# A GpSimd subtraction and a GpSimd power in a planned image-mixing kernel, with every engine's order planned anew

## The chip, the core and the metric

The kernel runs on one core of one Trainium2 chip. The metric is the device time of the whole program in microseconds (us), a median over several executions; lower is better. The engines are named as in the profile: PE (matrix products), DVE (VectorE), ACT (ScalarE), POOL (GpSimd) and SP (which here only starts transfers).

## What is computed

The input is a picture-like array `x` of 16 images, 128 rows, 128 columns and 128 channels, in 32-bit floats. It passes through two stages.

Stage one normalises `x` over channels, makes three gates from it by matrix products (forget and input by a sigmoid, delta by a softplus), and applies a 16-step complex recurrence with coefficients `Ar`, `Ai` that depend on the place in the picture:

```python
xn = (x - mean) / sqrt(var + 1e-6)                       # first root, per position
forget_gate = sigmoid(xn @ Wf + bf + 2.0)
input_gate  = sigmoid(xn @ Wi + bi)
delta       = softplus(xn @ Wd + bd) * 0.1
inp = delta * input_gate * (B * xn)                      # complex B
def step(h):
    Ah_r = Ar * h_r - Ai * h_i;  Ah_i = Ar * h_i + Ai * h_r
    return fg_r * Ah_r + inp_r, fg_i * Ah_i + inp_i      # 16 times from h = 0
x1 = x + h
```

Stage two normalises `x1` over channels (the second root) and runs a sigmoid recurrence over all tokens of an image, then adds the result to `x1`. The change leaves stage two alone.

## The kernel before

**Stage one, by picture row.** The function that builds the program (`metaformer`) works on one picture row of all 16 images at a time: 128 partitions (the columns) by 16 images by 128 channels, so a full tile holds 2048 elements in a partition. 128 rows are run, 12 of them to a turn of a hardware loop (`rows`, with the first 12 and the last ones written out).

**The sixteen steps in closed form.** The recurrence is a 2x2 matrix per element applied 16 times, so it is computed by repeated squaring with the trace and the determinant of that matrix. These are tiles with one value for each complex pair, 128x1024 in shape: `TR1` (named `trace1`) and `DT1` (`det1`), then `DT2 = DT1^2`, `TR2`, `HS2` (`half2`), `TR4`, `HS4`, `NN` (`n_coef`), `KK` (the same memory as `det4`) and `K1`. One intermediate result, called e2 here, is `HS2 - 0.25 - DT2`. In listings the final digit of a name is left out, so `half`, `trace` and `det` stand for several tiles, and `rstd_x`/`nmr_x` stand for those of the first root and of the second.

**Who does what in a row.** DVE carries the element-wise chain: products of two 128x1024 tiles in SBUF (`tensor_tensor`, or `scalar_tensor_tensor`, which also takes a constant), eight products that read one operand from PSUM (128x512, `psA` times a gate), and 32 `bn_stats` of 128x128 for the two normalisations. ACT computes sigmoids, squares, exponentials, logarithms and the normalised copies `xn` and `ln_x`. PE makes the gates, turns tiles and adds pairs of tiles (`add_up`, L280). POOL does three 128x1024 products (`TR1` at L456, `DT1` at L458, the product of the forget gates `FPROD` at L477), one power for the second root (`rstd2`, L437, 128x16), and starts the transfers that add one SBUF tile to another (`accum_op=ALU.add`). The first root (`rstd1`) is made by ACT and DVE: logarithm, exponential and square on ACT (L600 to L604) and two small DVE steps (`newton` L837, `rstd1` L857).

**What sets the order.** Every engine runs its instructions in the order written. Within the function `row(r, m)` of each engine, pieces for picture rows `r`, `r-1`, `r-2`, `r-3` (and `r-4` on PE) stand interleaved, in an order written out by a planner beforehand. Semaphores are the only link between the engines: an engine stops at a wait, with everything behind it. `rows` builds one turn after the other.

Of the kernel before, what the change touches and what calls it, by code (L numbers as in the profile page):

```python
# [26 lines left out]
def metaformer(nc, x, gate_w, gate_b, taps, dft, ident_in, ffn_w, ffn_v, gamma, beta, out):  # L27
# [17 lines left out]
    with ExitStack() as whole:  # L45
# [13 lines left out]
        with ExitStack() as ctx:  # L59
# [56 lines left out]
            a_straight = sem("a_straight")  # L116
            ah_sums = sem("ah_sums")
            b_cross = sem("b_cross")
            bx_sums_1 = sem("bx_sums_1")
            bx_sums_2 = sem("bx_sums_2")  # L120
            coef_raw = sem("coef_raw")
            coef_step_0 = sem("coef_step_0")
            coef_step_1 = sem("coef_step_1")
            coef_sums = sem("coef_sums")
# [3 lines left out]
            fah2 = sem("fah2")  # L128
            fah_ready_2 = sem("fah_ready_2")
            forget_prod_ready = sem("forget_prod_ready")  # L130
            forget_summed = sem("forget_summed")
            gain = sem("gain")
            gate_read_1 = sem("gate_read_1")
            gate_read_2 = sem("gate_read_2")
            gate_sums2 = sem("gate_sums2")
# [3 lines left out]
            level1_2 = sem("level1_2")  # L139
            level1_3 = sem("level1_3")  # L140
            level2 = sem("level2")
# [11 lines left out]
            norm_stored = sem("norm_stored")  # L153
            root2_ready = sem("root2_ready")
# [20 lines left out]
            xn = sem("xn")  # L175
            xn_turned0 = sem("xn_turned0")
            xn_turned_1 = sem("xn_turned_1")
            xnt_ready = sem("xnt_ready")
# [5 lines left out]
            LAST_DEPTH = 4  # L184
# [71 lines left out]
            def _(pe):  # L256
# [7 lines left out]
                TURN_READERS = [(xnt_ready, 4, 1, 1), (xnt_ready, 4, 2, 1), (xnt_ready, 4, 3, 1), (coef_raw, 1, 0, 0), (xnt_ready, 4, 0, 0)]  # L264
                GATE_READERS = [(gate_read_1, 10, 1, 1), (gate_read_1, 10, 2, 1), (gate_read_1, 10, 4, 1), (gate_read_1, 10, 5, 1), (gate_read_1, 10, 9, 1), (gate_read_1, 10, 6, 1), (gate_read_1, 10, 7, 1), (gate_read_1, 10, 8, 1), (gate_read_2, 2, 0, 1), (gate_read_2, 2, 1, 1), (gate_read_1, 10, 0, 0), (gate_read_1, 10, 3, 0)]
                ADD_READERS = [(inp_ready, 4, 2, 2), (inp_ready, 4, 3, 2), (fah_ready_2, 3, 0, 2), (fah_ready_2, 3, 1, 2), (fah_ready_2, 3, 2, 2), (fah2, 1, 0, 2), (inp_ready, 4, 0, 1), (inp_ready, 4, 1, 1), (scalar_coef, 2, 0, 2), (scalar_coef, 2, 1, 2)]
# [15 lines left out]

                def add_parts(bank, h, *terms):

                    for t in terms:
                        last = nc.tensor.matmul(psA[bank][:, :, :].rearrange("p a b -> p (a b)"), ident[:, :],
                                                halves(t, h).rearrange("p b c -> p (b c)"), start=t is terms[0], stop=t is terms[-1])
                    return last

                def row(r, m):  # L290
                    if on(r - 2):
                        bank_free(ADD_READERS, 2, 0, r)
                        pe.wait_ge(b_cross, 2 * (r - 2) + 2)
                        add_up(0, 3, PAS[(m - 2) % 2], PBuf).then_inc(bx_sums_2, 1)
                    if on(r - 1):
                        bank_free(TURN_READERS, 1, 0, r)
                        for b in range(4):
                            last = nc.tensor.transpose(psT[:, b, :], XN[:, 4 + b, :], ident[:, :])
                        last.then_inc(xn_turned_1, 1)
                    if on(r - 2):  # L300
                        bank_free(ADD_READERS, 2, 1, r)
                        add_up(1, 2, PAS[(m - 2) % 2], PBuf).then_inc(bx_sums_2, 1)
                    if on(r - 1):
                        bank_free(TURN_READERS, 1, 1, r)
                        for b in range(4):
# [1077 lines left out]
```

## Time and profile before

| what | value |
| --- | --- |
| median of 3 runs | 7336.1 us (7335.76 to 7336.29) |
| the profiled execution | 7335.53 us; its span, first to last instruction, 7333.7 us |
| DVE busy, whole span | 6611.3 us (90%) |
| PE, ACT, POOL busy | 6098.2, 5929.9, 2421.9 us |
| stage one | to about 5850 us of the span |

A row of a timeline reads: start in the span (us), duration (us), engine, line of the kernel, operation, output and inputs, shapes, how many were merged, and in brackets the idle time ahead of it with what ended it. Instructions on one engine overlap a little in the records, so what an instruction costs its engine is the distance from its start to the next one's start.

### The profile page before, as it was taken

How to read it: one execution, taken by the hardware profiler on the slowest of the kernel's cores; microseconds unless marked ns; L12 is line 12 of the kernel's file. 1: busy time of each engine (PE TensorE's matmuls, PEld its weight loads, DVE VectorE, ACT ScalarE, POOL GpSimd, SP SyncE). 2: the span in 40 equal slices, each digit the busy share in tenths (PEclk: the TensorE clock that was granted, in tenths of full speed). 3: DMA queues.
4: the chain of work that ended last, by engine and by line, in shares of the span. 5: the costliest groups of instructions: out<-in, count | busy, mean ns of one | idle time of the engine just before them, and what ended most of it. 6: DMA issues, size and time to landing. Idle time of an engine off the chain costs nothing. (4 is left out here: it accounts for less than half of the span.)

```text
span 7333.7 us, 114417 instructions
## 1 busy us (share of the span) xinstructions
PE 6098.2 (83%) x32270; PEld 4401.6 (60%) x32270; DVE 6611.3 (90%) x14567; ACT 5929.9 (81%) x12025; POOL 2421.9 (33%) x1669
## 2 busy tenths in 40 slices
PE   6888878878878878788878878878888689999997
PEld 4555555555555555555555555555555478888886
DVE  8999999999999999999999999999999856666664
ACT  7889988988989889989888888989899655555553
POOL 2444444444444434444444434444444300000000
PEclk9999988999989989988999988989999899999998
DMA  6777877777778777877877877777777668888886
GB/s 130 169 168 165 168 159 166 167 162 168 165 162 167 165 160 165 168 159 168 167 161 168 168 159 167 165 162 166 167 167 167 142 147 201 203 202 202 201 202 136
DMA packets 1067145, 1232.54 MB, mean 168 GB/s; under 512 B 86608, under 2 KB 902736, under 8 KB 1033808
## 3 DMA queue, kind: packets, MB, share of 16 engines
q0 software_dynamic: 165888, 671.16, 49.3%
q1 hardware_dynamic: 900688, 554.81, 28.7%
q8 instruction: 233, 3.82, 0.2%
q14 instruction: 336, 2.75, 0.1%
HBM read 284.13 MB, written 270.53 MB: 76 GB/s over the span
## 5 line engine op out<-in xcount | busy, mean ns | idle before, releaser
L280 PE MATMUL ps_add<-prod_a,ident 128*128 128x512 f32 x2048 | 1246.0, 694 | 1036.9 <-DVE prod_b L705 1007.4
L280 PEld LDWEIGHTS ps_add<-prod_a,ident 128*128 128x128 f32 x2048 | 386.9, 222 | 1344.2 <-issue 1246.5
L280 PE MATMUL ps_add<-prod_b,ident 128*128 128x512 f32 x2048 | 1165.5, 653 | 0.0
L1201 ACT ACTIVATE y_t<-ps_z,vec 128x256 f32<-128x256 f32 x1056 | 499.3, 473 | 456.9 <-PE ps_z L1135 456.9
L280 PEld LDWEIGHTS ps_add<-prod_b,ident 128*128 128x128 f32 x2048 | 440.3, 215 | 595.2 <-issue 595.2
L1278 DVE TENSOR_TENSOR out_half<-x_block,ps_out 128x512 f32<-128x512 f32 x512 | 351.1, 687 | 484.4 <-PE ps_out L1103 476.6
L477 POOL TENSOR_TENSOR forget_prod<-forget 128x1024 f32<-128x1024 f32 x128 | 340.2, 2658 | 926.6 <-ACT forget L577 926.6
L1107 PE MATMUL ps_z<-ln_t,ws_t 128*128 128x256 f32 x2112 | 628.0, 379 | 1.4 <-ACT ln_t L1180 1.4
L1135 PE MATMUL ps_z<-y_t,v_t 128*128 128x256 f32 x2104 | 627.5, 380 | 0.0
L449 POOL DMA_DIRECT2D x_row<-prod_a x128 | 109.8, 858 | 1490.7 <-DVE prod_a L717 1460.3
L1265 DVE TENSOR_SCALAR ln_block<-x_block,norm 128x128 f32<-128x128 f32 x2112 | 578.1, 341 | 14.7 <-DMA x_block<-x_dram 13.8
L437 POOL TENSOR_TENSOR rstd_x<-var,minus_half 128x16 f32<-128x16 f32 x128 | 483.5, 3777 | 291.3 <-DVE var L701 291.3
L629 ACT ACTIVATE ln_x<-x_row,nmr_x,rstd_x 128x128 f32<-128x128 f32 x1024 | 407.5, 480 | 59.0 <-DVE nmr_x L827 58.1
L1107 PEld LDWEIGHTS ps_z<-ln_t,ws_t 128*128 128x128 f32 x2112 | 401.1, 190 | 56.0 <-ACT ln_t L1180 1.8
L1180 ACT ACTIVATE ln_t<-ps_in 128x512 f32<-128x512 f32 x528 | 301.2, 596 | 149.5 <-PE ps_in L1094 141.7
L634 ACT ACTIVATE ln_x<-x_row,nmr_x,rstd_x 128x128 f32<-128x128 f32 x1024 | 406.1, 479 | 0.0
L456 POOL TENSOR_TENSOR trace<-forget_sum,coef 128x1024 f32<-128x1024 f32 x128 | 343.8, 2686 | 0.0
L1135 PEld LDWEIGHTS ps_z<-y_t,v_t 128*128 128x128 f32 x2104 | 335.4, 191 | 11.8
L458 POOL TENSOR_TENSOR det<-forget_prod,coef 128x1024 f32<-128x1024 f32 x128 | 341.4, 2667 | 0.0
L492 ACT ACTIVATE xn<-x_row,nmr_x,rstd_x 128x128 f32<-128x128 f32 x512 | 211.0, 482 | 157.6 <-DVE prod_b L705 155.3
L1094 PE MATMUL ps_in<-ident,ln_block 128*128 128x128 f32 x2112 | 300.0, 276 | 9.2 <-DVE ln_block L1265 9.0
L1103 PE MATMUL ps_out<-ident,y_t 128*128 128x128 f32 x2048 | 297.4, 273 | 5.3 <-DVE out_half L1278 4.7
(232 smaller groups left out, 18175.1 us busy)
## 6 DMA issues: line engine op xcount, KB each, us to landing
x_block<-x_dram SPq DMA_DIRECT2D x264, 512.0 KB, 5.8
x_row<-in_x_dram SPq DMA_DIRECT2D x256, 512.0 KB, 6.5
soft<-soft_relu POOLq DMA_DIRECT2D x128, 1024.0 KB, 10.1
x_row<-prod_a POOLq DMA_DIRECT2D x256, 512.0 KB, 6.0
x_row<-inp_vec POOLq DMA_DIRECT2D x256, 512.0 KB, 5.4
x_dram<-x_row SPq DMA_DIRECT2D x128, 1024.0 KB, 3.9
out_dram<-out_half SPq DMA_DIRECT2D x1024, 128.0 KB, 3.1
forget_sum<-forget POOLq DMA_DIRECT2D x128, 512.0 KB, 4.6
```

The source lines that it names most:

```text
L280: last = nc.tensor.matmul(psA[bank][:, :, :], ident[:, :], four(t, g), start=t is terms[0], stop=t is terms[-1])
L437: TT(rstd2[:, :], moment[1][5][:, :], minus_half[:, :], ALU.pow).then_inc(root2_ready, 1)
L456: TT(TR1[:, :, :], FSUM[:, :, :], coef[(m - 1) % 2][:, 0, :].unsqueeze(1).broadcast_to([P, NB, H]), ALU.mult).then_inc(trace1_ready, 1)
L458: TT(DT1[:, :, :], FPROD[:, :, :], coef[(m - 1) % 2][:, 3, :].unsqueeze(1).broadcast_to([P, NB, H]), ALU.mult).then_inc(det1_ready, 1)
L477: TT(FPROD[:, :, :], FGS[m % 2][:, 0, :, :], FGS[m % 2][:, 1, :, :], ALU.mult).then_inc(forget_prod_ready, 1)
L629: last = nc.scalar.activation(LNX[:, b, 0:C], X[(m - 3) % 4][:, b, :], ACT.Identity, bias=nmr2[:, b:b + 1], scale=rstd2[:, b:b + 1])
L634: last = nc.scalar.activation(LNX[:, b, 0:C], X[(m - 3) % 4][:, b, :], ACT.Identity, bias=nmr2[:, b:b + 1], scale=rstd2[:, b:b + 1])
L1107: nc.tensor.matmul(psZ[g][t % 2][:, 0:HALF], ws_t[:, :], LNT[n_slot % 2][:, chunks(g), t, :], start=True, stop=False)
L1135: nc.tensor.matmul(psZ[g][t % 2][:, 0:HALF], v_t[:, :], rhs, start=False, stop=True).then_inc(z_ready[g], 1)
L1201: nc.scalar.activation(Y[slot % 2][:, chunks(g), t, :], psZ[g][t % 2][:, 0:HALF].rearrange("p (j b) -> p j b", b=NB), ACT.Sigmoid, bias=ve ...
L1265: last = V.tensor_scalar(LN[slot % 2][:, j, :], XT[slot % 4][:, j, :], NORM[slot % 2][:, j:j + 1], NORM[slot % 2][:, TILES + j:TILES + j + ...
L1278: TT(o, XT[slot % 4][:, 4 * g:4 * g + 4, :], psO[g % 2][:, :, :], ALU.add).then_inc(added, 1)
```

## The change

It makes four edits to stage one, and then plans the order of all engines anew.

1. The first root is made by POOL's power, as the second one is. The three ACT steps and the two small DVE steps go; POOL gains an instruction of 128x16.
2. The subtraction in e2 becomes a POOL instruction on 128x1024: `HS2 = HS2 - DT2`. The constant moves into the product that used e2, so that DVE's two instructions (subtract, then multiply) become one.
3. The product of B and x is computed as it was.
4. The order within `row` is another on DVE, ACT, PE and POOL, and with it the banks' readers, the semaphores and their counts. The last piece on PE now belongs to row `r-3`, not `r-4`, so the written-out end is one row shorter. SP's order is the same.

A DVE instruction of 128x1024 whose two tensor inputs both lie in SBUF is called a two-tile instruction from here on. The core of the diff:

```diff
-                        STT(HS2[:, :, :], HS2[:, :, :], -0.25, DT2[:, :, :], A, S)
...
-                        TT(HS4[:, :, :], HS4[:, :, :], HS2[:, :, :], M).then_inc(level2, 1)
...
+                        TT(HS2[:, :, :], HS2[:, :, :], DT2[:, :, :], ALU.subtract).then_inc(e2_ready, 1)
...
+                        v.wait_ge(e2_ready, r - 2)
+                        STT(HS4[:, :, :], HS2[:, :, :], -0.25, HS4[:, :, :], A, M).then_inc(level2_3, 1)
...
-                        nc.scalar.activation(log_var[:, :], moment[0][5][:, :], ACT.Ln).then_inc(log_done, 1)
...
-                        STT(newton[:, :], moment[0][5][:, :], -0.5, guess_var_sq[:, :], M, M)
...
-                        STT(rstd1[:, :], newton[:, :], 1.5, guess[:, :], A, M).then_inc(rstd1_ready, 1)
...
+                        TT(rstd1[:, :], moment[0][5][:, :], minus_half[:, :], ALU.pow).then_inc(root1_ready, 1)
...
-            LAST_DEPTH = 4
+            LAST_DEPTH = 3
```

The order moves at three places that matter below. The first is DVE's stretch around the POOL product for the trace. Before, POOL's `trace` (it waits for `forget_summed` and coefficients) stands in its queue behind the two transfers that wait for `matrix_part`, and these are what DVE has just made when it comes to the following rows:

```order
L717 TENSOR_TENSOR prod_a<-prod_a,half 128x1024 [waits level1_3]
L718 TENSOR_TENSOR prod_a<-prod_a,half 128x1024
L721 SCALAR_TENSOR_TENSOR in_gate<-soft,in_gate 128x1024 [waits soft_added]
L724 TENSOR_TENSOR inp_vec<-ps_add,in_gate 128x512 [waits gain,bx_sums_1]
L726 TENSOR_TENSOR inp_vec<-ps_add,in_gate 128x512 [waits bx_sums_1]
L730 BN_STATS stats_x<-x_row 128x6 [waits x_loaded]
```

In the changed kernel POOL's `trace` (now L452) waits for `level1`, which DVE raises with `k_coef` (L755), and DVE goes on behind that instruction as follows:

```order
L755 SCALAR_TENSOR_TENSOR k_coef<-trace,half 128x1024 [waits level2_3]
L759 TENSOR_TENSOR prod_b<-xn,coef 128x1024 [waits ah_sums]
L762 TENSOR_TENSOR prod_a<-ps_add,forget 128x512 [waits ah_sums]
L763 TENSOR_TENSOR prod_a<-ps_add,forget 128x512
L766 SCALAR_TENSOR_TENSOR half<-half 128x1024 [waits level1,e1_added]
L767 SCALAR_TENSOR_TENSOR k_coef<-k_coef,det 128x1024
L770 SCALAR_TENSOR_TENSOR mag<-mag_sq 128x64 [waits coef_raw]
L774 SCALAR_TENSOR_TENSOR half<-half,det 128x1024 [waits n2_added,level1]
```

So only two instructions that read PSUM, and none of `bn_stats`, now follow the trigger of `trace`, and two-tile instructions stand on either side of them.

The second place is POOL's queue. Before, one row of it reads (transfers are called DMA):

```order
L437 TENSOR_TENSOR rstd_x<-var,minus_half 128x16 [waits norm_stored,var2_ready]
L441 DMA det<-n_coef 128x1024 [waits level2]
L445 DMA soft<-soft_relu 128x2048 [waits soft_log]
L449 DMA x_row<-prod_a 128x1024 [waits matrix_part]
L452 DMA x_row<-prod_a 128x1024 [waits matrix_part]
L456 TENSOR_TENSOR trace<-forget_sum,coef 128x1024 [waits forget_summed,coef_step_1]
L458 TENSOR_TENSOR det<-forget_prod,coef 128x1024 [waits forget_prod_ready]
```

And in the changed kernel, from the power for the first root (L487) to the product for the trace:

```order
L487 TENSOR_TENSOR rstd_x<-var,minus_half 128x16 [waits xn3,var1_ready]
L490 TENSOR_TENSOR half<-half,det 128x1024 [waits trace2_half_sq]
L493 TENSOR_TENSOR forget_prod<-forget 128x1024 [waits gate_read_1]
L494 DMA forget_sum<-forget 128x1024
L499 TENSOR_TENSOR rstd_x<-var,minus_half 128x16 [waits norm_stored,var2_ready]
L503 DMA soft<-soft_relu 128x2048 [waits soft_log]
L507 DMA det<-n_coef 128x1024 [waits level2_3]
L452 TENSOR_TENSOR trace<-forget_sum,coef 128x1024 [waits level1,forget_summed,coef_step_2]
```

The transfer into `det` has moved behind the larger one into `soft`, and the new subtraction stands between the two powers.

The third place is DVE's stretch behind the variance of the first root (L728 raises `var1_ready`, for which POOL's L487 waits). In the changed kernel it is a run of two-tile instructions up to L854, which reads PSUM:

```order
L728 TENSOR_TENSOR var<-dif_sq,var_half 128x16 [waits norm1_step]
L835 SCALAR_TENSOR_TENSOR inv_mag_eps<-mag_inv_mag,inv_mag 128x64 [waits coef_step_1]
L838 TENSOR_TENSOR prod_a<-xn,coef 128x1024 [waits matrix_added0]
L842 TENSOR_TENSOR prod_a<-xn,coef 128x1024 [waits xn3,matrix_added1]
L845 SCALAR_TENSOR_TENSOR trace<-det,trace 128x1024 [waits trace2_sq]
L849 SCALAR_TENSOR_TENSOR scale<-inv_mag_eps,mag_sig 128x64 [waits mag_sig_ready,coef_step_1]
L852 SCALAR_TENSOR_TENSOR n_coef<-trace,det 128x1024 [waits level2_2]
L854 TENSOR_TENSOR inp_vec<-ps_add,in_gate 128x512 [waits bx_sums2]
```

In the kernel before, the only power (L437) starts behind L701 of the second normalisation, and DVE has a single two-tile instruction (L816) ahead of one that reads PSUM (L818).

## Rows read from the trace of the kernel before

**Rows 1.** The page, busy time of each engine (share of the span) and instructions.
```profile
PE 6098.2 (83%) x32270; PEld 4401.6 (60%) x32270; DVE 6611.3 (90%) x14567; ACT 5929.9 (81%) x12025; POOL 2421.9 (33%) x1669
```
**Rows 2.** Busy time in one stretch: PE, PEld, DVE, ACT, POOL, clock, DMA share, GB/s.
```profile
2000.00:2500.00 500.00, 406.17 (x2048) 272.76 (x2047) 491.38 (x1025) 442.16 (x892) 207.97 (x144) 0.90 0.78 165
```
**Rows 3.** L705's own rows: duration min/median/max, first and last start; its idle time.
```profile
L705 DVE TENSOR_TENSOR prod_b<-xn,coef x128: 1217/1219/1227, 48.4 to 5784.4; 128x1024 f32<-128x1024 f32 x128
...
  issue: 48.7, 8
```
**Rows 4.** DVE's timeline over one picture row, from L705 to L705.
```profile
5696.89 1.22 DVE L705 TENSOR_TENSOR prod_b<-xn,coef 128x1024 f32<-128x1024 f32 x1
...
5737.80 0.17 DVE L837 SCALAR_TENSOR_TENSOR newton<-var,guess_var_sq 128x16 f32<-128x16 f32 x1
5737.89 1.22 DVE L840 SCALAR_TENSOR_TENSOR k_coef<-trace,half 128x1024 f32<-128x1024 f32 x1
5739.02 0.22 DVE L843 TENSOR_TENSOR mag<-mag,inv_mag 128x64 f32<-128x64 f32 x1
...
5741.22 0.17 DVE L857 SCALAR_TENSOR_TENSOR rstd_x<-newton,guess 128x16 f32<-128x16 f32 x1
5741.43 0.17 DVE L859 SCALAR_TENSOR_TENSOR nmr_x<-mean_sum,rstd_x 128x16 f32<-128x16 f32 x1
5741.52 1.22 DVE L705 TENSOR_TENSOR prod_b<-xn,coef 128x1024 f32<-128x1024 f32 x1
```
**Rows 5.** DVE's timeline from L721 to L740, then POOL's over the same time.
```profile
2035.64 1.22 DVE L721 SCALAR_TENSOR_TENSOR in_gate<-soft,in_gate 128x1024 f32<-128x1024 f32 x1
2036.96 0.69 DVE L724 TENSOR_TENSOR inp_vec<-ps_add,in_gate 128x512 f32<-128x512 f32 x1
2037.57 0.68 DVE L726 TENSOR_TENSOR inp_vec<-ps_add,in_gate 128x512 f32<-128x512 f32 x1
...
2041.27 1.70 DVE L740 TENSOR_TENSOR prod_a<-inp_vec,coef 128x1024 f32<-128x1024 f32 x1
...
2036.87 2.70 POOL L456 TENSOR_TENSOR trace<-forget_sum,coef 128x1024 f32<-128x1024 f32 x1
2039.20 2.68 POOL L458 TENSOR_TENSOR det<-forget_prod,coef 128x1024 f32<-128x1024 f32 x1
```
**Rows 6.** DVE's L789 and POOL's product L477, in two picture rows.
```profile
2010.57 1.22 DVE L789 SCALAR_TENSOR_TENSOR trace<-det,trace 128x1024 f32<-128x1024 f32 x1
...
2010.93 3.08 POOL L477 TENSOR_TENSOR forget_prod<-forget 128x1024 f32<-128x1024 f32 x1 [6.30 <-ACT forget L577]
...
5590.02 1.22 DVE L789 SCALAR_TENSOR_TENSOR trace<-det,trace 128x1024 f32<-128x1024 f32 x1
...
5590.73 2.74 POOL L477 TENSOR_TENSOR forget_prod<-forget 128x1024 f32<-128x1024 f32 x1 [5.98 <-ACT forget L577]
```
**Rows 7.** DVE's instructions around POOL's power L437, then the power.
```profile
2017.78 0.18 DVE L701 TENSOR_TENSOR var<-dif_sq,var_half 128x16 f32<-128x16 f32 x1
2017.88 1.22 DVE L816 SCALAR_TENSOR_TENSOR det<-trace,half 128x1024 f32<-128x1024 f32 x1
...
2019.63 1.21 DVE L820 SCALAR_TENSOR_TENSOR det<-det 128x1024 f32<-128x1024 f32 x1
...
2018.12 3.78 POOL L437 TENSOR_TENSOR rstd_x<-var,minus_half 128x16 f32<-128x16 f32 x1 [2.41 <-DVE var L701]
```
**Rows 8.** The page, transfers: queue, count, KB each, median us from issue to landing.
```profile
soft<-soft_relu POOLq DMA_DIRECT2D x128, 1024.0 KB, 10.1
...
forget_sum<-forget POOLq DMA_DIRECT2D x128, 512.0 KB, 4.6
...
half<-det POOLq DMA_DIRECT2D x128, 512.0 KB, 6.5
det<-n_coef POOLq DMA_DIRECT2D x128, 512.0 KB, 4.7
```
**Rows 9.** PE's waits from 1900 to 4000 us: total, times, longest.
```profile
PE ps_add L280 <- DVE prod_b L705: 367.0, 46, 14.1
```

More of the change, by code:

```diff
@@ L336, in row @@
                     if on(r - 1):
+                        bank_free(GATE_READERS, 4, 0, r)
+                        for b in range(4):
+                            last = nc.tensor.matmul(psG[:, 0, b * C:(b + 1) * C], XNT[:, 12 + b, :], wg[:, 2 * C:3 * C], start=True, stop=True)
+                        last.then_inc(gate_sums_1, 1)
+                        bank_free(GATE_READERS, 4, 1, r)
+                        for b in range(4):
+                            last = nc.tensor.matmul(psG[:, 1, b * C:(b + 1) * C], XNT[:, 8 + b, :], wg[:, 0 * C:1 * C], start=True, stop=True)
@@ new lines, in row @@
+                        last
+                        bank_free(GATE_READERS, 4, 2, r)
+                        for b in range(4):
+                            last = nc.tensor.matmul(psG[:, 2, b * C:(b + 1) * C], XNT[:, 4 + b, :], wg[:, 0 * C:1 * C], start=True, stop=True)
+                        last.then_inc(gate_sums_1, 1)
+                    if on(r - 2):
+                        bank_free(ADD_READERS, 2, 0, r)
+                        add_up(0, 2, PAS[(m - 2) % 2], PBuf).then_inc(bx_sums2, 1)
@@ new lines, in row @@
+                    if on(r):
+                        bank_free(TURN_READERS, 1, 4, r)
+                        pe.wait_ge(xn3, r + 1)
+                        for b in range(4):
+                            last = nc.tensor.transpose(psT[:, b, :], XN[:, 12 + b, :], ident[:, :])
+                        last.then_inc(xn_turned, 1)
+                    if on(r - 1):
+                        bank_free(ADD_READERS, 2, 9, r)
+                        pe.wait_ge(a_cross, 2 * (r - 1) + 1)
+                        add_up(1, 0, PAS[(m - 1) % 2], PBuf)
@@ L586, in row @@
+                    if on(r - 3):
+                        for b in range(1 * HB, 2 * HB):
+                            last = nc.scalar.activation(LNX[:, b, 0:C], X[(m - 3) % 4][:, b, :], ACT.Identity, bias=nmr2[:, b:b + 1], scale=rstd2[:, b:b + 1])
+                        last.then_inc(lnx_ready, 1)
+                    if on(r):
+                        if from_row(r, 1):
+                            act.wait_ge(coef_step_2, 3 * (r - 1) + 3)
                         act.wait_ge(coef_sums, r + 1)
@@ L734, in row @@
                             last = V.bn_stats(stats1[:, b, :], X[m % 4][:, b, :])
-                        for b in range(0, 4):
-                            last = V.bn_stats(stats1[:, b, :], X[m % 4][:, b, :])
                         last.then_inc(stats1_ready, 1)
@@ new lines, in row @@
+                        TT(pairs(four(PAS[(m - 2) % 2], 0)), pairs(psA[1][:, :, :]), FGS[(m - 2) % 2][:, :, 0:4, :].rearrange("p k b c -> p b k c"), M).then_inc(fah_ready_2, 1)
+                    if on(r - 3):
+                        v.wait_ge(x1_ready0, 16 * (r - 2))
+                        for b in range(0, 4):
+                            last = V.bn_stats(stats2[:, b, :], X[(m - 3) % 4][:, b, :])
+                        for b in range(4, 8):
+                            last = V.bn_stats(stats2[:, b, :], X[(m - 3) % 4][:, b, :])
```

678 lines of the change are left out of this document (332 added, 346 removed).

## The prediction, as put on record before the changed kernel ran

> **What bounds the kernel now.** I read the busy times first. DVE is busy for 90% of the span, ACT for 81%, PE for 83%, POOL for 33% [rows 1]. In a stretch of stage one DVE is busy for 491.38 of 500 us, ACT for 442.16, PE for 406.17, POOL for 207.97 [rows 2]. So stage one goes at DVE's speed, and what an edit is worth is what it takes off DVE's queue, plus the waits that it puts in.
>
> Next I read one picture row on DVE. From L705 to the next L705 it takes 5741.52 - 5696.89 = 44.63 us, and its instructions follow one another without idle time [rows 4]. L705 runs 128 times, from 48.4 to 5784.4 us; idle time ahead of it is 48.7 us in all, in 8 places, at the turns of the hardware loop [rows 3]. I leave that alone: both kernels take 12 rows to a turn.
>
> Being busy is not the same as working. L740 lasts 1.70 us, where a two-tile instruction lasts 1.22 and costs the queue 1.13 (L840 to L843) [rows 4, 5]. POOL's L458 runs beside it until 2041.88, and L740 ends at 2042.97, 1.09 us behind it [rows 5]. The other way round, L477 starts in the middle of DVE's L789: it ends at 2014.01 in one row and at 5593.47 in another, 2.22 us behind L789's end both times (2011.79 and 5591.24, to a hundredth), and so takes 3.08 or 2.74 us [rows 6]. A two-tile instruction on DVE and a POOL product shut each other out, and whoever came first finishes. L724 and L726, which read one operand from PSUM, run at 0.69 and 0.68 us beside L456 and are not held up, nor are the `bn_stats` between them and L740 [rows 5].
>
> The Trainium skill has this as a rule (SBUF — State Buffer, Who interferes with whom): a DVE instruction with two SBUF inputs and a GpSimd instruction that reads SBUF block one another for the whole instruction, and the order of issue decides who waits. The trace agrees, with the 1.09 and 2.22 us just named.
>
> **The change on DVE, per picture row.**
> - One two-tile instruction goes (e2 and its product become one): -1.13 [rows 4].
> - `newton` goes: -0.09 (L837 to L840). `rstd1` goes: -0.21 (L857 to L859) [rows 4].
> - The new order has no POOL product beside L740's successor, L806. POOL's `det` (L462) waits in its queue for the transfer behind L781, as L456 does now behind that of L718, which ends 0.09 us into L721: L456 starts 2036.87 - 2035.73 = 1.14 us behind it [rows 5]. The two PSUM reads and sixteen `bn_stats` that follow L781 take 2041.27 - 2036.96 = 4.31 us [rows 5], and POOL needs 1.14 + 2.68 = 3.82. So the 1.70 - 1.22 = 0.48 of L740 goes: -0.48.
> - L724 follows L721, on whose result it waits, by 1.32 us, not 1.13 [rows 5]. In the new order other instructions stand between: -0.19.
>
> Without anything new a row would be 44.63 - 2.10 = 42.53 us.
>
> **What it adds: POOL's instructions beside DVE.** I placed each against the order of DVE.
> - *The product for the trace, L452.* L755 triggers it. Let L755 end at 0. L759, two-tile, has started at -0.09 and ends at 1.13. POOL starts 0.16 us after its trigger, as L437 after L701 (2017.96 to 2018.12) [rows 7], finds L759 reading, and ends 2.22 us behind it [rows 6], at 3.35. DVE covers this with only L762 and L763: they take it from 1.05 to 2.27 (0.61 each [rows 5]). L766 is a two-tile instruction; free, it would end at 2.27 + 1.22 = 3.49; shut out, it ends at 3.35 + 1.09 = 4.44 [rows 5]. Cost: +0.95, in every row. This is the new wait that takes back the most.
> - *The subtraction, L490, and `FPROD`, L493.* They run one behind the other at 2.33 us distance (L456 to L458) [rows 5]. L490 comes behind the first power, which I expect to end about when DVE is at L852. POOL then waits for L852's end, and needs 2.22 + 2.33 = 4.55 us. DVE's cover is L854, L855, sixteen `bn_stats` and L870: 4.31 + 0.61 = 4.92 us [rows 5, 6]. Cost nothing; the margin is 0.37 us. If it is gone, the small two-input steps of the second moments wait next.
> - *The two powers, L487 and L499.* No row shows a power that starts inside a run of two-tile instructions. L437 starts 0.24 us behind L816's start, ends at 2021.90, 2.80 us behind L816's end (2019.10), and yet L820, which starts at 2019.63, runs its normal 1.21 us [rows 7]. So a power waits for its turn, reads, and lets go within 0.53 us. It costs DVE between 0 and 0.53 us, twice a row: 0 to 1.06. I take 0.15 each, +0.30, nearer to 0, because the tile is 128x16, 64 times smaller than the product that holds DVE for its whole length.
> - With POOL getting its turn at the first gap, the second power ends 2.80 us behind L876's end, and L884, which waits for it, comes three two-tile instructions behind L876: 3 x 1.13 = 3.39 us. Cost nothing, margin 0.6.
>
> **What it adds elsewhere.** ACT loses the logarithm, exponential and square of 128x16. It is idle for (500 - 442.16)/500 x 44.63 = 5.2 us of a row [rows 2], and would still be idle for some 3 us of a row that is 2 us shorter; I cost its new order at nothing. If that is wrong, `trace2_sq` (for L845) is late first. PE waits 367.0/46 = 8.0 us in a row for L705 [rows 9]: room enough.
>
> **The sum.** 42.53 + 0.95 + 0.30 = 43.78 us, 0.85 less than now. 125 of 128 picture rows are full on DVE, those at the ends partly: 125 x 0.85 = 106 us. The profiled execution took 7335.5 us (span 7333.7), the median is 7336.1. So 7336.1 - 106 = **7230 us**. The bounds of the unknown cost: with powers at nothing, 1.15 a row, 7192; with 1.06, 0.09 a row, 7325.
>
> **Rivals.**
> 1. *Nothing new shuts DVE out* (POOL's product starts late enough or yields): 2.10 x 125 = 262 us, 7074. For it: POOL is busy for only 42% of the stretch [rows 2]. Against: rows 5 and 6 show both sides blocking, and nothing lets POOL's L452 start later than its trigger. Half of it, with some other stall gone, gives some 7130.
> 2. *A late transfer or a late ACT takes the place of what goes.* The transfer into `det`, L507, on which L774 waits, now follows the 1024 KB into `soft`, L503. In one queue the second of two transfers lands later (`half<-det` 6.5 against 4.6 for `forget_sum`, issued just ahead, same size); `soft` takes 10.1 behind `det`'s 4.7 [rows 8]. If it takes 10.1 alone, and 2.5 more for `det`, that is 12.6 us behind the row's end, and DVE reaches L774 about 12.2 us into it: 0.4 us a row, 7280. From 0.85 us on there is no gain; two such waits would give 7340 to 7400. For it: every edge between the engines is new. Against: ACT's and PE's idle time, and a smaller `soft` time when it starts on an empty queue.
> 3. *POOL does not get its turn* (slower). If DVE's next two-tile instruction goes ahead of a POOL instruction that is waiting, L487 waits through L838, L842, L845, L849 and L852, 3 x 1.13 + 0.13 = 3.5 us more. `FPROD` then reaches the second moments, is passed over through L876 to L881, and only gets in when DVE stops at L884; the power L499 stands behind it. DVE waits 2.22 + 2.80 = 5.0 us there. The row becomes 43.5 + 5.0 = 48.5, 3.9 more than now: 7820. It decides as soon as DVE waits more than 0.9 us at L884. No row tells who goes first when both stand ready: behind L789 and L816 DVE's next instruction is one that doesn't compete [rows 6, 7]. The skill's rule by order of issue, named above, would give POOL its turn.
>
> **Chances.** The forecast, 7190 to 7290: 0.54. Rival 1 and what lies between: 0.14. Rival 2: 0.22, about a third of it still faster. Rival 3: 0.07. Else, slower by a stall that I don't see: 0.03. A difference of 0.2% (15 us) is about what can be told from none. Faster by more: 0.54 + 0.14 + 0.07 = 0.75. Within: 0.08. Slower: 0.17. The range, 7110 to 7345, reaches halfway to rival 1 and takes in the powers at their dearest and most of rival 2; it leaves out rival 3.
>
> **What would show it.** In the profile after: L766 at about 2.2 us instead of 1.22, L452 about 3.2 us long, ending 2.2 behind L759. L838 or L842, and L878, a little longer than 1.22. L806 at 1.22. L490 ending 2.2 us behind L852, and L493 ending ahead of the second moments. No idle time ahead of L884, L774 and L845. L743 to L743 at 43.8 us. I am wrong if L766 is at 1.22 (then the time is near rival 1's), or if DVE stands idle ahead of L774, L845 or L884, or if L487 ends 2.8 us behind L852 rather than L838.

## The result, and the profile after

The changed kernel takes 7217.5 us (median of 3 runs, 7215.73 to 7218.55), where the one before takes 7336.1 (7335.76 to 7336.29). The ratio is 0.9838, with a 95% interval of 0.9824 to 0.9852. That is 118.6 us less; 106 were forecast, and the forecast time was 7230. The profiled execution took 7215.7 us, and its span is 7213.9.

The page of the profile after, its busy times (to be read beside [rows 1]):

```profile
PE 6157.3 (85%) x32270; PEld 4453.6 (62%) x32270; DVE 6494.4 (90%) x14183; ACT 5854.8 (81%) x11639; POOL 3388.2 (47%) x1925
```

DVE has 384 instructions fewer (three kinds, 128 of each) and is busy for 116.9 us less, almost what the kernel gained. POOL has 256 more and is busy for 966.3 us more. The same stretch of stage one as in [rows 2], columns as there:

```profile
2000.00:2500.00 500.00, 421.11 (x2110) 284.81 (x2109) 490.62 (x1011) 446.24 (x876) 299.05 (x171) 0.93 0.78 168
```

DVE is still the engine without idle time: 490.62 of 500 us, as before (491.38). POOL went from 208 to 299.

Next, where the gain lies. `gram`, DVE's last instruction of stage one, tells it. These are its own rows in the kernel before (L864) and after (L889); the two times behind the durations are its first and last start.

```profile
L864 DVE COPY gram<-ps_gram x1: 295/295/295, 5857.0 to 5857.0; 128x129 f32<-128x129 f32 x1
```

```profile
L889 DVE COPY gram<-ps_gram x1: 293/293/293, 5738.3 to 5738.3; 128x129 f32<-128x129 f32 x1
```

It starts 118.7 us earlier, so stage one made the whole difference, and stage two none. Now the row period. The product that was L705 is L743:

```profile
L743 DVE TENSOR_TENSOR prod_b<-xn,coef x128: 1208/1215/1223, 37.9 to 5658.7; 128x1024 f32<-128x1024 f32 x128
```

The median distance of its 128 starts is 43.59 us; between those of L705 it was 44.65. So a row is 1.06 us shorter (forecast: 0.85). Over 127 rows that is 134.8 us, but from first to last start there are only 115.2 us less (5736.0 to 5620.8). 19.6 us are given back in rows that are longer than the median: at the turns of the loop, and at both ends. Two experiments with a longer loop body come back to this.

The rows on which the forecast rested most are those around POOL's product for the trace, DVE first, then POOL:

```profile
3005.87 1.22 DVE L759 TENSOR_TENSOR prod_b<-xn,coef 128x1024 f32<-128x1024 f32 x1
3007.00 0.68 DVE L762 TENSOR_TENSOR prod_a<-ps_add,forget 128x512 f32<-128x512 f32 x1
3007.60 0.68 DVE L763 TENSOR_TENSOR prod_a<-ps_add,forget 128x512 f32<-128x512 f32 x1
3008.20 2.18 DVE L766 SCALAR_TENSOR_TENSOR half<-half 128x1024 f32<-128x1024 f32 x1
3010.31 1.21 DVE L767 SCALAR_TENSOR_TENSOR k_coef<-k_coef,det 128x1024 f32<-128x1024 f32 x1
```

```profile
3006.03 3.27 POOL L452 TENSOR_TENSOR trace<-forget_sum,coef 128x1024 f32<-128x1024 f32 x1 [3.63 <-DVE k_coef L755]
```

L759 has the turn and ends at 3007.09. POOL's L452, which starts at 3006.03, ends at 3009.30, that is 2.21 us behind it. L762 and L763 read PSUM and aren't held up; L766 lasts 2.18 us and ends 1.08 behind L452. It costs its queue 3010.31 - 3008.20 = 2.11 us, 0.98 more than the 1.13 of a free one.

The other place is the two powers and the subtraction, from L838 on:

```profile
3028.10 1.22 DVE L838 TENSOR_TENSOR prod_a<-xn,coef 128x1024 f32<-128x1024 f32 x1
3029.23 1.24 DVE L842 TENSOR_TENSOR prod_a<-xn,coef 128x1024 f32<-128x1024 f32 x1
3030.40 1.21 DVE L845 SCALAR_TENSOR_TENSOR trace<-det,trace 128x1024 f32<-128x1024 f32 x1
3031.53 0.21 DVE L849 SCALAR_TENSOR_TENSOR scale<-inv_mag_eps,mag_sig 128x64 f32<-128x64 f32 x1
3031.67 1.21 DVE L852 SCALAR_TENSOR_TENSOR n_coef<-trace,det 128x1024 f32<-128x1024 f32 x1
```

```profile
3028.12 3.99 POOL L487 TENSOR_TENSOR rstd_x<-var,minus_half 128x16 f32<-128x16 f32 x1 [0.38 <-DVE var L728]
3032.09 3.01 POOL L490 TENSOR_TENSOR half<-half,det 128x1024 f32<-128x1024 f32 x1
3035.07 2.35 POOL L493 TENSOR_TENSOR forget_prod<-forget 128x1024 f32<-128x1024 f32 x1
```

L487 ends at 3032.11, 2.79 us behind L838's end (3029.32), so POOL got its turn between L838 and L842. L842 to L845 is 1.17 us instead of 1.13: the power costs DVE 0.04. L490 ends at 3035.10, 2.22 us behind L852's end (3032.88), and L493 ends at 3037.42, ahead of the second moments (3037.69).

DVE's waits from 1900 to 4000 us (total, times, longest), in the kernel before and then after:

```profile
DVE prod_b L705 <- issue: 24.3, 4, 6.2
```

```profile
DVE inp_vec L854 <- PE ps_add L283: 22.6, 4, 6.0
DVE coef L733 <- issue: 9.6, 4, 2.5
DVE half L774 <- DMA det<-n_coef: 1.5, 2, 1.2
DVE in_gate L822 <- ACT in_gate L550: 0.8, 4, 0.2
```

In that stretch the loop turns four times. Ahead of L705 a turn used to cost DVE 6.1 us. Now DVE waits 2.4 us at its own turn and then 5.6 us for PE, which turns too. The late transfer of rival 2 shows up twice, with 1.5 us in all. The large transfer ahead of it, `soft`, takes 7.1 us to land, where it took 10.1 [rows 8]:

```profile
soft<-soft_relu POOLq DMA_DIRECT2D x128, 1024.0 KB, 7.1
```

### The profile page after: what moved, and what is told of

Same layout as the page of the kernel before. It is cut to its first block and busy times, and to the rows that moved or that the text cites. A ratio compares the mean times of both kernels' runs of the same rounds, so it can differ in the third digit from the quotient of the medians.

```text
span 7213.9 us, 114284 instructions
## 1 busy us (share of the span) xinstructions
PE 6157.3 (85%) x32270; PEld 4453.6 (62%) x32270; DVE 6494.4 (90%) x14183; ACT 5854.8 (81%) x11639; POOL 3388.2 (47%) x1925
## 5 line engine op out<-in xcount | busy, mean ns | idle before, releaser
L283 PE MATMUL ps_add<-prod_a,ident 128*128 128x512 f32 x2048 | 1277.3, 710 | 874.2 <-DVE prod_b L879 620.9
L283 PE MATMUL ps_add<-prod_b,ident 128*128 128x512 f32 x2048 | 1183.5, 663 | 0.0
L452 POOL TENSOR_TENSOR trace<-forget_sum,coef 128x1024 f32<-128x1024 f32 x128 | 415.2, 3244 | 457.4 <-DVE k_coef L755 457.4
L1290 DVE TENSOR_SCALAR ln_block<-x_block,norm 128x128 f32<-128x128 f32 x2112 | 578.2, 344 | 13.9 <-DMA x_block<-x_dram 9.8
L487 POOL TENSOR_TENSOR rstd_x<-var,minus_half 128x16 f32<-128x16 f32 x128 | 508.8, 3975 | 76.4 <-DVE var L728 76.2
L499 POOL TENSOR_TENSOR rstd_x<-var,minus_half 128x16 f32<-128x16 f32 x128 | 482.5, 3769 | 81.9 <-DVE var L728 81.9
L490 POOL TENSOR_TENSOR half<-half,det 128x1024 f32<-128x1024 f32 x128 | 379.4, 2964 | 39.8 <-ACT half L578 39.8
L493 POOL TENSOR_TENSOR forget_prod<-forget 128x1024 f32<-128x1024 f32 x128 | 301.5, 2356 | 7.3 <-ACT forget L587 7.2
```

The costliest lines, as they stand in the source:

```text
L283: last = nc.tensor.matmul(psA[bank][:, :, :], ident[:, :], four(t, g), start=t is terms[0], stop=t is terms[-1])
L452: TT(TR1[:, :, :], FSUM[:, :, :], coef[(m - 2) % 2][:, 0, :].unsqueeze(1).broadcast_to([P, NB, H]), ALU.mult).then_inc(trace1_ready, 1)
L487: TT(rstd1[:, :], moment[0][5][:, :], minus_half[:, :], ALU.pow).then_inc(root1_ready, 1)
L490: TT(HS2[:, :, :], HS2[:, :, :], DT2[:, :, :], ALU.subtract).then_inc(e2_ready, 1)
L499: TT(rstd2[:, :], moment[1][5][:, :], minus_half[:, :], ALU.pow).then_inc(root2_ready, 1)
L1290: last = V.tensor_scalar(LN[slot % 2][:, j, :], XT[slot % 4][:, j, :], NORM[slot % 2][:, j:j + 1], NORM[slot % 2][:, TILES + j:TILES + j + ...
```

## The experiments

Four kernels first: one halves the new stall, three put the edits into the old order.

**Half of the trace product.** In the rows of the loop (108 of 128), POOL's L452 is done on half of its tile; the other half is left out.

```diff
-TT(TR1[:, :, :], FSUM[:, :, :], ...)
+TT(halves(TR1, 0), halves(FSUM, 0), ...)
```

Expected: 

> The changed kernel, with POOL's first trace product (L452) done on one half of its 128x1024 tile in the rows of the loops; the other half of it is left out, in the simulator's sense that its old content stays. Theory (while POOL's product of two full tiles has its turn, VectorE's next instruction with two full operands, L766, waits for its end): the product is 1.1 us shorter, L766 falls from 2.18 to about 1.2 us, and the row by 0.95 to 1.0 us, in some 108 rows: about 7113 us. Rival (L766 is long for another reason, such as its own wait for a signal of POOL or ScalarE, or VectorE is not what bounds the row here): L766 or the row stays as it is, 7205 to 7220 us.

Measured: 7135.3 us (7131.3 to 7140.0), 82 less than the changed kernel. L766, here L769, has a median of 1.21 us:

```profile
L769 DVE SCALAR_TENSOR_TENSOR half<-half x128: 1207/1214/2185, 92.5 to 5620.5; 128x1024 f32<-128x1024 f32 x128
```

Inside the loop an undisturbed row takes 42.63 us, outside it 43.57. So the block is POOL's product, and it costs 0.94 us a row. 0.94 x 108 = 102 us; 20 of them are given back, at longer turns and in rows with small waits for ScalarE and for the transfer into `det`, so the kernel stays 22 us above the 7113 expected.

**The root alone, in the old order.** POOL's power takes the place of the three ACT steps and the two DVE ones; nothing else moves.

```diff
+pool.wait_ge(var1_ready, r + 2)
+pool.wait_ge(xn, 2 * r + 2)
+TT(rstd1[:, :], moment[0][5][:, :], minus_half[:, :], ALU.pow).then_inc(root1_ready, 1)
 TT(FPROD[:, :, :], ...)
```

Expected: 

> The kernel before, with only the first root by POOL's power: ScalarE's Ln, Exp and Square of 128x16 and VectorE's two small instructions go, the power of the next row stands in POOL's queue ahead of the product FPROD; the order of everything else is the old one. Theory (VectorE bounds stage one, and a power of 128x16 shuts it out for a few hundredths of a microsecond): the two small instructions, 0.09 and 0.21 us, less 0.03, come off each of 127 rows: about 34 us, 7302 us. Rival (a power holds VectorE's two-operand instructions for its own 2.8 us wherever it runs beside them): up to 2 us more a row, above 7400 us. If the power cost the 0.15 us that was forecast, 7317 us.

Measured: 7298.7 us (7297.3 to 7301.1), ratio 0.9952 (0.9935 to 0.9968). The row goes from 44.65 to 44.36, 0.29 less of the 0.30 that the two small instructions took. Here the power costs next to nothing.

**The difference alone, in the old order.** POOL's subtraction stands ahead of `FPROD`; DVE loses L783.

```diff
+pool.wait_ge(trace2_half_sq, r)
+TT(HS2[:, :, :], HS2[:, :, :], DT2[:, :, :], ALU.subtract).then_inc(e2_ready, 1)
 TT(FPROD[:, :, :], ...)
```

Expected: 

> The kernel before, with only the second squares' difference by POOL (VectorE's L783 goes, the factor -0.25 moves into L821); the subtraction stands in POOL's queue behind the product L474, and the order of everything else is the old one. Theory: the subtraction of 128x1024 with 128x1024 takes 2.2 us, and in the old order it lies beside VectorE's instructions with two full operands, one of which it makes 1.65 to 1.87 us longer; less the 1.13 us that L783 took, the row is 0.5 to 0.75 us longer: 7400 to 7430 us. So the gain of the change hangs on where the planner puts the subtraction. Rival (the place doesn't matter, VectorE is one instruction shorter and takes the gain): 1.13 us less in each of 127 rows, about 7193 us.

Measured: 7569.8 us (7566.6 to 7581.4), ratio 1.0323 (1.0305 to 1.034). It is slower by 234 us, where I had expected 64 to 94. I had counted one instruction of DVE that is shut out. There are two. DVE's rows in one such row, then POOL's (L478 is the subtraction, L481 `FPROD`):

```profile
3078.31 2.21 DVE L705 TENSOR_TENSOR var<-dif_sq,var_half 128x16 f32<-128x16 f32 x1
...
3082.18 2.03 DVE L788 SCALAR_TENSOR_TENSOR coef<-mag_sq 128x64 f32<-128x64 f32 x1
```

```profile
3078.12 2.38 POOL L478 TENSOR_TENSOR half<-half,det 128x1024 f32<-128x1024 f32 x1 [2.64 <-ACT half L564]
3081.78 2.35 POOL L481 TENSOR_TENSOR forget_prod<-forget 128x1024 f32<-128x1024 f32 x1 [1.28 <-ACT forget L581]
```

L478 ends at 3080.50 and L705 at 3080.52; L481 ends at 3084.13 and L788 at 3084.21. DVE's instructions are tiny ones (0.18 and 0.22 us when free), and they stand there all the same until POOL is through. Such a row takes 44.65 - 1.13 + 2.04 + 1.82 = 47.4 us, and the median measured is 47.37. Others take 45.1 to 45.3, where only the second is shut out. `FPROD` lay beside `bn_stats`, covered, in the old kernel; DVE's delay moved it out of its cover.

**Both edits, in the old order.** Expected: 

> The kernel before with both edits (the difference by POOL and the first root by POOL's power) in the old order of all engines. Theory: the sum of the two single edits, 7365 to 7400 us, or some 20 us more where the power is pushed back by the subtraction ahead of it and comes late for the VectorE instruction that needs it. Rival (the new order is not what brings the gain): 7160 to 7220 us, at or below the changed kernel's 7217.5.

Measured: 7462.8 us (7461.6 to 7465.0), ratio 1.0174 (1.0157 to 1.0191). The theory held in its sign, not in its size: the single edits as measured sum to 234 - 37 = 197 us, and the two together cost 127. From one L711 (the L705 of the kernel before) to the next almost every row takes 45.4 to 45.8 us, with a median of 45.65, which is 1.0 more than before. What changes from row to row is where DVE loses it, as POOL's instructions fall beside other ones of DVE: in some 75 rows the small L790 lasts 1.8 us instead of 0.22 and the large L808 2.0 instead of 1.21, and in 19 others it is `var`, with 2.2 to 2.4 us instead of 0.18. So the two edits that take 1.4 us off DVE's queue make the old kernel slower, and the new order turns this into a gain of 1.6%.

The next four look at the split of the stall, the powers' price, the loop, and the power's part in the new order.

**The trace product in two halves.** The first half stands where L452 stood, beside the two products out of PSUM. The second goes beside DVE's first `bn_stats`, ACT's square of it one instruction later, and the small `mag_newton` ahead of L781.

```diff
+TT(halves(TR1, 0), halves(FSUM, 0), ...).then_inc(trace1_ready, 1)
...
 nc.gpsimd.dma_start(halves(X[(m - 3) % 4], 0), ...).then_inc(matrix_added0, 16)
+TT(halves(TR1, 1), halves(FSUM, 1), ...).then_inc(trace1_rest, 1)
```

Expected: 

> The changed kernel, complete, with POOL's first trace product in two halves of 128x512: the first where the whole one stood, beside VectorE's two products out of PSUM; the second behind the first of the two picture adds, beside VectorE's first statistics. ScalarE's square of the product moves behind the next XNT copy, and the small mag_newton ahead of the second L781 product, so that no two-operand instruction lies in the statistics' cover. Theory: VectorE's block at L766 goes (0.96 us a row) and the second half finds its cover: row 42.6 to 42.7 us, 7100 to 7140 us. Rival (the cover beside the first statistics, some 3.7 us, is too short for half of one product and the whole of another, or the later trace2 makes ScalarE late and VectorE wait for it): part or all comes back, 7160 to 7240 us.

Measured: 7200.2 us (7175.6 to 7210.9), ratio 0.9813 (0.979 to 0.9836). An undisturbed row is 43.01 us, and every few rows there is one of 45.3. The cause is my move of `mag_newton` (L787): it now waits for ACT's `guess_sq`, ten times between 1900 and 4000 us and for 13.1 us in all. In such a row POOL's half takes its turn during the wait and then shuts out `mag_newton` itself, which lasts 1.55 us instead of 0.21.

```profile
3013.26 1.55 DVE L787 SCALAR_TENSOR_TENSOR mag_newton<-mag,guess_sq 128x64 f32<-128x64 f32 x1 [1.28 <-ACT guess_sq L659]
```

**One more power a row.** It runs on POOL where POOL was idle, ahead of L452 and beside DVE's two-tile instructions L743, L749 and L755, and nothing uses its output.

```diff
 nc.gpsimd.dma_start(KK[:, :, :], NN[:, :, :], accum_op=ALU.add).then_inc(n2_added, 16)
+TT(spare[:, :], rstd2[:, :], minus_half[:, :], ALU.pow).then_inc(spare_done, 1)
```

Expected: 

> The changed kernel with one more power of 128x16 on POOL in each row, its output unused, issued behind the det4 add, where POOL is idle and VectorE runs its instructions with two full operands back to back. Theory (a power gives VectorE's port up after it has read its 128x16 operands): 0.03 to 0.05 us a row, 7221 to 7225 us. As forecast for the two powers: 0.15 us a row, 7237 us. Rival (a power shuts VectorE out for its whole execution): up to 2.8 us a row, 7400 to 7580 us.

Measured: 7230.8 us (7226.3 to 7240.7), which is 13 more than the changed kernel. The power lasts 3.96 us, and the median row grows by 0.07 (43.59 to 43.66); between the starts of the two small instructions behind L743 there are 0.16 us instead of 0.10. So a power that gets its turn behind the running instruction costs 0.02 to 0.07 us: half of my 0.15 or less, and far from its own length.

But it doesn't always get that turn. In 19 of the 128 rows the power lasts 5.5 us. One of them, DVE first (L749, L755 and L761 are the L743, L749 and L755 of the changed kernel, and L772 its L766):

```profile
2789.74 1.21 DVE L749 TENSOR_TENSOR prod_b<-xn,coef 128x1024 f32<-128x1024 f32 x1
2791.18 1.21 DVE L755 SCALAR_TENSOR_TENSOR half<-half,n_coef 128x1024 f32<-128x1024 f32 x1
2792.32 0.21 DVE L758 SCALAR_TENSOR_TENSOR coef<-mag_sq 128x64 f32<-128x64 f32 x1
2795.94 2.78 DVE L772 SCALAR_TENSOR_TENSOR half<-half 128x1024 f32<-128x1024 f32 x1
```

```profile
2789.83 5.48 POOL L513 TENSOR_TENSOR spare<-rstd_x,minus_half 128x16 f32<-128x16 f32 x1
2795.30 2.34 POOL L454 TENSOR_TENSOR trace<-forget_sum,coef 128x1024 f32<-128x1024 f32 x1
```

The power stands ready from 2789.83 on, L755 starts 1.35 us later and goes ahead all the same. The power ends at 2795.31, which is 4.36 us behind L749's end and 2.78 behind L758's: it was passed over until then. POOL's trace product behind it starts 1.5 us later than in the other rows, ends later, and shuts L772 out for longer (2.78 us instead of 2.18), so that such a row is 0.57 us longer. These rows and the 0.07 of the others make more than the span grows by in the profiled run (10.6 us); shorter rows at the turns of the loop and at the end give some of it back.

The rule of the Trainium skill (SBUF — State Buffer, Who interferes with whom), by which the one that issues first has the shared ports for the whole instruction, holds here for POOL's products of 128x1024, which keep L766 out until they end. For its powers of 128x16 the trace disagrees: they end 2.8 us behind the DVE instruction that they waited for, and DVE stands back for 0.02 to 0.07 of these. Nor does the first to issue come first in those 19 rows.

**A longer loop body.** 36 rows are written out in the loop, which runs 3 times, in place of 12 rows and 9 times.

```diff
-with eng.Fori(1, ROWS // 12) as i:
-    for m in range(12):
-        row(12 * i + m, m)
+with eng.Fori(1, 4) as i:
+    for m in range(36):
+        row(36 * i - 24 + m, m % 12)
```

Expected: 

> The changed kernel with the same order of everything, but a loop body of 36 rows that runs 3 times in place of one of 12 rows that runs 9 times. Theory (rows at a turn of the loop are 8.85 us longer in sum, 2.44 in one and 6.4 in the next, of which 2.4 to 2.8 us a turn are more than before and are what the change gives back): 6 turns less, some 53 us, about 7165 us. Rival (these microseconds come from the program's length, such as fetching code, and a longer body pays them within): 7205 to 7225 us.

Measured: 7142.1 us (7141.9 to 7144.4), ratio 0.974 (0.9724 to 0.9756), the best so far. `gram` starts at 5684.1, which is 54.2 us earlier, as the theory has it (9.0 us for each of six turns). A further 20 us, which no theory of mine had, lie behind the last instruction that the profile's views show: from the start of `flag`, DVE's last, to the end of the span there are 44.6 us in the changed kernel and 24.2 here. The two `flag` rows, of the changed kernel and of this one:

```profile
7169.35 0.14 DVE L1343 TENSOR_SCALAR flag<-worst 1x1 int32<-1x1 f32 x1
```

```profile
7115.90 0.14 DVE L1343 TENSOR_SCALAR flag<-worst 1x1 int32<-1x1 f32 x1
```

In that time the engines only step through the rest of a loop that reads `flag` again and again (L981 to L986). SP's own records in the two traces have the same 86 steps behind `flag`, but in the changed kernel ten pauses of 1.7 to 3.1 us lie between steps of this loop, 24.5 us in all, and here a single one of 2.4. Beside the pauses the DMA queue that the page calls `q14 instruction` is at work: it carries 21 packets of 8 KB behind `flag` in the changed kernel and 6 here. So these 20 us are pauses at the end of the program, likely for the loading of instructions, and no gain of stage one. Why the longer loop body avoids them stays open.

**The root taken back, in the new order.** The power L487 goes, ACT's three steps and DVE's two come back.

```diff
-TT(rstd1[:, :], moment[0][5][:, :], minus_half[:, :], ALU.pow).then_inc(root1_ready, 1)
...
+STT(newton[:, :], moment[0][5][:, :], -0.5, guess_var_sq[:, :], M, M).then_inc(newton_done, 1)
...
+STT(rstd1[:, :], newton[:, :], 1.5, guess[:, :], A, M).then_inc(rstd1_ready, 1)
```

Expected: 

> The changed kernel in its new order, with the first root taken back from POOL: ScalarE's Ln, Exp and Square of 128x16 stand behind the last Ln of the softplus, where ScalarE has 1.2 us idle, and VectorE's two small instructions at the start of the row. Simple theory (each edit has its own price in any order): +0.30 - 0.03 us a row, 7250 us. Theory of the order (the power's 4 us hold POOL's subtraction L490 back until VectorE's last two-operand instruction before the second statistics; without it the subtraction starts at L842's end, shuts L845 out for about 2.1 us, and the product behind it shuts L849 out for about 2.2 us): 4 us a row or more, above 7600 us.

Measured: 7563.2 us (7557.0 to 7568.2), ratio 1.0314 (1.0297 to 1.0331). It is 346 us slower than the changed kernel for an edit that is worth 0.3 us a row on its own. In a row of 48.99 us the subtraction (L486) and `FPROD` (L489) come when nothing covers them:

```profile
2707.11 3.38 DVE L855 SCALAR_TENSOR_TENSOR trace<-det,trace 128x1024 f32<-128x1024 f32 x1
2710.42 2.37 DVE L859 SCALAR_TENSOR_TENSOR scale<-inv_mag_eps,mag_sig 128x64 f32<-128x64 f32 x1
```

```profile
2706.78 2.63 POOL L486 TENSOR_TENSOR half<-half,det 128x1024 f32<-128x1024 f32 x1 [2.28 <-ACT half L574]
2709.38 3.33 POOL L489 TENSOR_TENSOR forget_prod<-forget 128x1024 f32<-128x1024 f32 x1
```

L855 and L859 (L845 and L849 of the changed kernel) are 2.2 us longer each, 4.3 in all, as I had worked out. It isn't so in every row, which is why the time stays below the 7600 that I expected: the rows alternate between 45.1, some 46.0 to 46.5 and 49.0 us. A part of the 346 us is another thing, and the next kernel separates it.

The last four.

**The root taken back, the subtraction held.** To the kernel above one wait is added, so that POOL's subtraction comes behind L852 as in the changed kernel.

```diff
+pool.wait_ge(coef_step_1, 6 * (r - 1) + 6)
 pool.wait_ge(trace2_half_sq, r - 1)
 TT(HS2[:, :, :], HS2[:, :, :], DT2[:, :, :], ALU.subtract).then_inc(e2_ready, 1)
```

Expected: 

> The kernel with the first root taken back from POOL (7563 us), with one more wait: POOL's subtraction waits until VectorE's scale (L849 of the changed kernel) is done, so that it has its turn behind L852 as in the changed kernel. Theory (what cost 346 us was the subtraction's place alone, and the power's own price is small): 43.6 + 0.30 - 0.03 = 43.9 us a row, 7245 to 7265 us. Rival (the root on ScalarE and VectorE is itself what is dear, by ScalarE's three small instructions and their waits): above 7400 us.

Measured: 7439.5 us (7435.0 to 7451.6), ratio 1.0139 (1.0122 to 1.0156). So the missing delay accounts for 124 of the 346 us, and the other 222 are those of the root. DVE's two instructions would be 0.3 of them a row, 38 us. Most of the rest is a wait, here in total, times and longest from 1900 to 4000 us:

```profile
DVE newton L738 <- ACT guess_var_sq L620: 42.6, 39, 1.2
```

I put ACT's three steps behind its last logarithm because ACT was idle there for 1.2 us, but DVE needs them at the start of the row, before ACT gets there. 1.1 us came of it in each of these 39 rows. About every third row loses another 1.3 in small waits for PE and ACT. The rival was right in this part: the root on ScalarE and VectorE is itself dear, in the place that I gave it. What the power is worth in the new order with a better place for the root can't be told from it. Only the order's part is shown: take POOL's 4 us away, and its next two instructions leave their cover.

**The split, with mag_newton moved on.** It stands behind the `bn_stats`, ahead of the product L806.

Expected: 

> The split of the trace product as in the kernel before this one in the study, but with the small mag_newton behind VectorE's first statistics, ahead of L811's product, in place of ahead of the second L781 product. There it waited 0.28 us a row for ScalarE's guess_sq, and in some rows POOL's half product took its turn in that wait and cost 2.29 us more. Theory (that wait is all that was wrong): 42.7 us a row with no rows of 45.3, 7115 to 7135 us. Rival (the new cover is too short anyway, and DT1's product now shuts out the mag_newton or the product behind it): 0.3 to 1 us a row, 7150 to 7200 us.

Measured: 7190.9 us (7188.7 to 7196.8), ratio 0.9804 (0.9788 to 0.982). The rival was right. The cover is too short by half a microsecond: POOL's `det` product (L466) still runs when DVE reaches `mag_newton`.

```profile
3046.81 2.99 POOL L466 TENSOR_TENSOR det<-forget_prod,coef 128x1024 f32<-128x1024 f32 x1
```

```profile
3048.38 0.85 DVE L803 BATCH_NORM_STATS2 stats_x<-x_row 128x6 f32<-128x128 f32 x4
3049.15 0.74 DVE L807 SCALAR_TENSOR_TENSOR mag_newton<-mag,guess_sq 128x64 f32<-128x64 f32 x1
3049.82 1.21 DVE L810 TENSOR_TENSOR prod_a<-inp_vec,coef 128x1024 f32<-128x1024 f32 x1
```

L466 ends at 3049.80; L807, free 0.13 us of the queue, takes 0.67. The median row is 43.18, just the 42.63 of the first experiment and 0.54. Of the 0.41 us by which a row is shorter than in the changed kernel, 52 us, half is given back, again at turns and by waits for ScalarE and for the transfer into `det`.

**Split and longer loop.** Expected: 

> The same with a loop body of 36 rows run 3 times. Theory: what the split gives and what the longer body gives add up, 7035 to 7070 us. Rival (both take the same idle time, or ScalarE bounds the row once VectorE is faster): 7090 to 7130 us.

Measured: 7105.4 us (7103.3 to 7108.8), ratio 0.9685 (0.9668 to 0.9701). It takes 230.7 us less than the kernel before, measured beside it (7336.1), and 112 less than the changed one. The time lies in the rival's range and not in the theory's, though not for the rival's reason: the split with the short loop had brought only 27 us. From there the longer loop brings 85.5 us more, where it had brought the changed kernel 75.4, so the two gains as measured do add up. Some 20 us of either come from the end of the program.

**The kernel before with the longer loop.** Expected: 

> The kernel before with the loop body of 36 rows run 3 times. Theory (a turn of its loop costs 6.1 to 7 us, against 8.85 in the changed kernel): 6 turns less, 36 to 42 us, 7294 to 7300 us; the changed kernel gained 54 us in stage one by the same edit, so that over long loops the change would be worth what its row period says. Rival (a turn costs both kernels the same, and the 19.6 us given back lie elsewhere): 7280 us.

Measured: 7270.3 us (7268.1 to 7271.0), ratio 0.9909 (0.9893 to 0.9926). `gram` starts 43.9 us earlier (at 5813.1), so a turn costs the old kernel 7.3 us in stage one and the changed one 9.0, and again about 20 us more come behind the last instruction shown. In all it is 66 us, where I had expected 36 to 42. The median row stays at 44.65. With both loops long, the change is worth 7270.3 - 7142.1 = 128.2 us, 9.6 more than with the short ones; six turns less at 1.7 us say 10.3.

## Why the prediction was right, and where it was off

**What bounds the kernel.** Right. DVE paces stage one before and after: the first experiment freed 0.97 us a row on its queue (L766 from 2.18 to 1.21), and the undisturbed row became 0.94 shorter. Of the 102 us of all these rows 82 came through; the rest went into longer turns and into waits for ACT and for the transfer into `det`, so these aren't far behind.

**What goes on DVE, 2.10 us.** Right in sum: -2.10, with the 0.98 of L766 and 0.07 for the powers put in, is -1.05, and the row as measured is 1.06 shorter. The root's 0.30 is shown by an experiment (0.29). No run takes the subtraction back from POOL in the new order, and none has the new order with neither edit, so the other terms, the 0.67 us of the order among them, rest on rows alone. L806, the successor of the blocked L740, is at its free length in the median:

```profile
L806 DVE TENSOR_TENSOR prod_a<-inp_vec,coef x128: 1198/1206/3672, 65.6 to 5674.0; 128x1024 f32<-128x1024 f32 x128
```

**The trace product, +0.95.** Right, in mechanism and size: 0.98 in the trace, 0.94 by experiment. L766 at 2.18 us, L452 at 3.27, its end 2.21 behind L759's, are the numbers that were said.

**The powers, +0.30.** The term that was mis-sized. The trace shows 0.04 for the first and 0.03 for the second (L878 lasts 1.24), one more power costs 0.07, and the root alone in the old order cost 0.01. With 0.07 for the two in place of 0.30 this explains the 0.21 us a row by which the forecast was short.

**The subtraction and `FPROD`, nothing, margin 0.37.** Right: L493 ends 0.27 us ahead of the second moments. But I saw in it a margin, and not how much hangs on it. The difference by POOL costs nothing in this one place; in the old order it made the kernel 234 us slower.

**POOL gets its turn, L884 doesn't wait.** Right for this kernel, and rival 3 is refuted here: POOL was let in between L838 and L842, which stand back to back. L487 ends 2.8 us behind L838, and not behind L852, in 127 of 128 rows, and L499 as often behind L876. It is no rule for every place, though. With one more power a row, that power was passed over in 19 of 128 rows, which is what rival 3 describes, on a small scale.

**Late transfer, late ACT, PE.** Nothing in an undisturbed row, as forecast; `soft` lands in 7.1 us. But at each turn of the loop L854 now waits 5.6 us for PE. I had left the turns alone because both kernels have 12 rows to one. That was the other step that missed.

**The sum.** 125 rows at 0.85 made 106 us; 127 rows at 1.06 make 134.8, less 19.6 given back. Of these, the long rows at the 8 turns hold 12.1 (70.9 us over the median in place of 58.8) and the first and last row periods 13.9, while the rows between have 6.4 less over the median than they had. The two misses, 0.23 us a row too dear for the powers and the turns left out, went in opposite directions, and it is luck that the total came closer than its terms were.

## What to carry to other kernels

Moving an instruction from VectorE to POOL is priced by what VectorE does while it runs, not by what it frees: look for a cover (PSUM reads, `bn_stats`) at least as long as POOL's instruction counted from the end of VectorE's last two-operand one, and count the short two-operand instructions as victims too. An instruction that looks like pure cost on POOL may be what holds the next one back until its cover comes, so an edit of this kind is tried together with its order, and never judged in the old one. Measure the undisturbed row and the loop's turns apart: they can move against each other.

## What the runs showed of the hardware that I had not expected

- A VectorE instruction of 128x16 or 128x64 with two SBUF operands is shut out like a large one: 0.18 and 0.22 us became 2.21 and 2.03 beside POOL's instructions of 128x1024.
- POOL's power of 128x16 takes 3.8 to 4.0 us beside two-operand instructions of VectorE, if it gets its turn behind the one that is running, and keeps VectorE back for only 0.02 to 0.07 of them.
- When both engines stand ready and VectorE's two-operand instructions are back to back, POOL mostly gets in behind the one that is running. In the changed kernel this held in 127 of 128 rows for each of the powers L487 and L499 and the product L452. An extra power at another place was passed over in 19 of 128 rows; it then lasted 5.5 us and made the row 0.57 us longer.
- A turn of the hardware loop cost 7.3 and 9.0 us in these two kernels, in stage one, and a body three times as long saved 43.9 and 54.2 us there. About 20 us more went at the end of the program, where SP paused ten times for 1.7 to 3.1 us in both kernels with the short body and once with the long one, and the DMA queue `q14 instruction` carried 21 packets in place of 6. Why the longer body avoids this no run here says.
